# Six heads' softmax denominators by ScalarE, and other order around the masked layers, in a four-layer graph attention kernel

## The diff under test

Heads 5, 7, 9, 11, 13 and 15 (of 0 to 15) are direct: ScalarE adds the source score to a row of target scores with a leaky ReLU (`Prelu`) and takes `Exp` with a running sum, for each of the eight blocks, in place of eight signs; their sign sums on TensorE are gone. The row comes from HBM as a second set of rows beside the exponentials. The values of a direct head are scaled by VectorE in one operation instead of eight by ScalarE. The squares of the second mask come in heads 1 to 4 instead of 1 to 8. In the first map the 22 small products of weights and score vectors stand between the tiles, and the second map's source row ahead of the counts of neighbours. In layers 2 and 3 the layernorm, the turn and the values of the next batch go in halves, the values are scaled by ScalarE tile by tile (`late_values`) instead of by VectorE in one, and tiles and products stand in another order.

```diff
+LATE_VALUES = (LAST_HEAD + 2, LAST_HEAD + 3, LAST_HEAD + 4)
+HALVED_NORMS = ((2, 1), (3, 0), (3, 1))
...
+DIRECT = tuple(FIRST_HEAD + i for i in (5, 7, 9, 11, 13, 15))
+SIGN_HEADS = HEAD_MAPS - len(DIRECT)
+
+
+
+DEN_BLOCKS = {False: (0, 0, 3), True: (3, 5, T)}
+
+DEN_ROW_AFTER = {4: 1, 6: 2, 8: 3, 10: 4, 12: 5}
+
+
+SQUARES_AT = {1: (0, 2), 2: (2, 3), 3: (3, 6), 4: (6, 8)}
+
+
+def is_direct(m):
+    return m in DIRECT
+
+
+def sign_index(m):
+
+    return m - FIRST_HEAD - sum(d < m for d in DIRECT)
...
+            def spread_den_row(d):
+
+                b, hd = batch_of(DIRECT[d]), head_of(DIRECT[d])
+                if d < 2:
+                    sp.wait_ge(cols_done, d + 1)
+                else:
+                    sp.wait_ge(direct_den, T * (d - 1 if d in (2, 3) else d))
+                sp.dma_start(den_row(d), row_exps_d[b, 1, hd:hd + 1].to_broadcast([P, N])).then_inc(den_row_in[d % 2], 16)
...
+            def half_norm(layer, b, half):
+
+                l, ts = norm_index(layer, b), slice(TH * half, TH * half + TH)
+                row_stats(layer, b, half)
+                dve.wait_ge(stats_done, 2 * l + half + 1)
+                for it in range(T)[ts]:
+                    last = nc.vector.bn_aggr(mom[:, l, it, :], stats[:, it, :])
+                if half == 0:
+                    last.then_inc(half_moments, 1)
+                    dve.wait_ge(half_moments, HALVED_NORMS.index((layer, b)) + 1)
+                else:
+                    last.then_inc(moments_done, 1)
+                    dve.wait_ge(moments_done, l + 1)
+                    nc.vector.tensor_scalar(var_eps[:, l], mom[:, l, :, 1], EPS, None, ALU.add).then_inc(var_ready, 1)
+                if layer == 2:
+                    dve.wait_ge(head_v_ready, sign_index(FIRST_HEAD + H * (b + 1)))
+                nc.vector.tensor_tensor(h[:, b, ts], x[:, b, ts], mom[:, l, ts, 0:1].to_broadcast([P, TH, D]),
+                                        ALU.subtract).then_inc(centred, 1)
+
+            def late_factor(m):
+
+                l = norm_index(masked_layer(m), batch_of(m))
+                wait_for(dve, late_value, T * LATE_VALUES.index(m))
+                dve.wait_ge(u_ready, masked_index(m) + 1)
+                nc.vector.tensor_tensor(factor[:], v[:, m % 2, :, D], rstd[:, l], ALU.mult).then_inc(factor_ready, 1)
...
+                if is_direct(m):
+                    d = DIRECT.index(m)
+                    dve.wait_ge(direct_den, T * (d + 1))
+                    nc.vector.tensor_scalar(minus_den[:], dens_direct[:, d % 2], -2.0, None, ALU.mult).then_inc(head_den, 1)
+                    scale_from_den(m)
+                    return
...
+            def direct_values(m):
+
+                b, hd = batch_of(m), head_of(m)
+                dve.wait_ge(exps_ready, b + 1)
+                dve.wait_ge(h_ready, b + 1)
+                dve.wait_ge(tile_used, T * (m - 1))
+                nc.vector.tensor_tensor(v[:, m % 2, :, 0:D], h[:, b], batch_cols[:, b, U, :, hd].unsqueeze(2).to_broadcast([P, T, D]),
+                                        ALU.mult).then_inc(direct_v_ready, 1)
...
+                nc.vector.tensor_copy(head_r[:, 1].rearrange("p h t -> p t h"), args[:, 0])
+                nc.vector.tensor_scalar(row_bias[:, b], tops[:], T_MAX, -SHIFT, ALU.min, ALU.add)
+                nc.vector.tensor_scalar(den_bias[:, b], tops[:], T_MAX, -SLOPE, ALU.min, ALU.mult).then_inc(den_args, 1)
...
+                    if k == T - 1 and is_direct(m + 1):
+                        direct_values(m + 1)
...
             for half in range(2):
                 weigh_last(half)
-                row_stats(2, 1, half)
-            row_moments(2, 1)
-            centre(2, 1)
+                half_norm(2, 1, half)
+            tile(l2_a, 6)
             prepare(l2_b)
             exponents(masked_index(l2_b))
-            scale_values(l2_b)
+            tile(l2_a, 7)
+            late_factor(l2_b)
...
+            def late_values(m, lo, hi):
+
+                act.wait_ge(factor_ready, masked_index(m) + 1)
+                act.wait_ge(v_copied, masked_index(m) + 1)
+                act.wait_ge(tile_used, T * (m - 1))
+                for jt in range(lo, hi):
+                    nc.scalar.activation(v[:, m % 2, jt, 0:D], v_raw[:, jt], ACT.Copy,
+                                         scale=factor[:, jt:jt + 1]).then_inc(late_value, 1)
...
+            def leaky_row(m, it):
+
+                b, hd, d = batch_of(m), head_of(m), DIRECT.index(m)
+                if it == 0:
+                    act.wait_ge(den_row_in[d % 2], 16 * (d // 2 + 1))
+                    act.wait_ge(den_args, b + 1)
+                wait_for(act, direct_den, T * d + it - 1)
+                nc.scalar.activation(leaky_pair[it % 2], den_row(d), ACT.Prelu, bias=row_bias[:, b, it, hd:hd + 1],
+                                     alpha=SLOPE).then_inc(leaky_made, 1)
+
+            def sum_exps(m, it):
+
+                b, hd, d = batch_of(m), head_of(m), DIRECT.index(m)
+                if it == 0 and d >= 2:
+                    act.wait_ge(head_den, DIRECT[d - 2] - FIRST_HEAD + 1)
+                act.wait_ge(leaky_made, T * d + it + 1)
+                nc.scalar.activation(leaky_pair[it % 2], leaky_pair[it % 2], ACT.Exp, bias=den_bias[:, b, it, hd:hd + 1],
+                                     accum_out=dens_direct[:, d % 2, it:it + 1]).then_inc(direct_den, 1)
+
+            def direct_dens(m, lo, hi):
+
+                for it in range(lo, hi):
+                    leaky_row(m, it)
+                    if it > lo:
+                        sum_exps(m, it - 1)
+                sum_exps(m, hi - 1)
...
+                early, done, late = DEN_BLOCKS[is_direct(m)]
+                if is_direct(m):
+                    direct_dens(m, early, done)
+                else:
+                    for k in range(TH):
+                        signs(m, k)
                 if m > FIRST_HEAD + 1:
                     tanh(m - 2)
                 if m == LAST_HEAD - 1:
                     exps(LAST_HEAD + 1)
-                for k in range(TH, T):
-                    signs(m, k)
-                if m < LAST_HEAD:
+                if is_direct(m):
+                    direct_dens(m, done, late)
+                else:
+                    for k in range(TH, T):
+                        signs(m, k)
+                if m < LAST_HEAD and not is_direct(m + 1):
                     scale_head_values(m + 1)
+                if is_direct(m + 1):
+                    direct_dens(m + 1, 0, DEN_BLOCKS[False][2])
...
+                for jt in range(*SQUARES_AT.get(m - FIRST_HEAD, (0, 0))):
+                    square_piece(jt)
...
+            products(0, 0, range(TH))
             mean(0)
+            products(0, 0, range(TH, T))
             products(0, 1)
             products(0, 2)
 
             pe.wait_ge(row_ready, 2)
             turn_half(0, 1, 0)
-            keep_warm(8, spare_ps)
+            layer_scores()
+            head_scores(0, 2)
             products(0, 3)
             values_half(1, 0)
             turn_half(0, 1, 1)
+            head_scores(2, 4)
             products(0, 4)
             values_half(1, 1)
+            head_scores(4, 6)
             spread_max(1)
+            head_scores(6, H)
+            products(0, 5)
+            source_row(1)
 
             pe.wait_ge(v_copied, B)
             for jt in range(T):
                 pe.wait_ge(gt_made, jt + 1)
                 count_neighbours(0, jt)
-            products(0, 5)
             mean(1)
             products(0, 6)
             for half in range(2):
                 spread_empty(0, half)
-            source_row(1)
             add_empty(0)
             products(0, T - 1)
-            layer_scores()
-            head_scores(0, 1)
-            products(1, 0)
-            head_scores(1, 3)
-            products(1, 1)
-            head_scores(3, 6)
-            products(1, 2)
-            head_scores(6, H)
+            for k in range(3):
...
+                products(1, k)
 
             pe.wait_ge(acc_read, 2)
+            pe.wait_ge(wa_copied, 2)
...
-                    if k == SIGNS_AT.get(m, SIGNS_MOSTLY_AT):
+                    if k == SIGNS_AT.get(m, SIGNS_MOSTLY_AT) and not is_direct(m):
...
             products(l2_a, 0)
+            project(LAST_HEAD, 0, TH)
             products(l2_a, 1)
-            project(LAST_HEAD)
+            project(LAST_HEAD, TH, T)
             products(l2_a, 2)
-            products(l2_a, 3)
-            products(l2_a, 4)
 
             pe.wait_ge(row_ready, 2 * row_step(l2_a))
             pe.wait_ge(tanh_ready, 2 * HEAD_MAPS)
-            turn(2, 1)
-            values(l2_b)
+            turn_half(2, 1, 0)
+            products(l2_a, 3, range(TH))
+            values_half(l2_b, 0)
+            turn_half(2, 1, 1)
+            products(l2_a, 3, range(TH, T))
+            values_half(l2_b, 1)
             spread_max(l2_b)
-            products(l2_a, 5)
+            products(l2_a, 4)
```

(123 more changed lines are left out.)

60 lines of the change are left out of this document (32 added, 28 removed).

## The computation

```python
def layer0(h, adj, W, a):            # 2 and 3 alike; 2 ends in elu; W turned in 2 and 3
    Wh = h @ W
    e = leaky_relu(Wh @ a[:F][:, None] + (Wh @ a[F:])[None, :], 0.2)
    return softmax(where(adj > 0, e, NEG_BIG)) @ Wh

def layer1(x, adj, W, a, avg_w, avg_b):       # for each of 8 heads
    hW = x @ W[hd]
    e = softmax(leaky_relu(s1[:, None] + s2[None, :], 0.2))
    att = where(adj > 0, e, -9e15)
    return sum(avg_w[hd] * sigmoid(att @ hW)) + avg_b

for layer in range(4):
    x = x + layer(relu(layernorm(x)), adj)
```

## Baseline

| | |
|---|---|
| median of 3 runs | 439.02 us (438.72 to 440.08) |
| profiled execution | 440.54 us, span of its slowest core 438.7 us |
| granted clock of the cores | 0.994 to 1.000 |
| PE busy | 423.2 us (96%) |
| DVE busy | 372.5 us (85%) |
| ACT busy | 264.7 us (60%) |
| POOL busy | 69.0 us (16%) |
| chain that ended last | PE 82%, DVE 9%, issue 2%, ACT 1% |

### Profiler output for the unedited kernel

One profiled execution on the slowest core, in us unless ns is written; L12 is line 12 of the kernel. 1 busy time (PEld: TensorE's weight loads), 2 busy tenths in 40 slices (PEclk: granted clock), 3 DMA queues, 4 the chain that ended last, 5 costly groups with the idle time before them and its releaser, 6 DMA issues.

```text
span 438.7 us, 7113 instructions; the slowest of 8 cores (435.0 to 438.7 us)
## 1 busy us (share of the span) xinstructions
PE 423.2 (96%) x2711; PEld 274.1 (62%) x2711; DVE 372.5 (85%) x641; ACT 264.7 (60%) x420; POOL 69.0 (16%) x78
## 2 busy tenths in 40 slices
PE   7989899999999999999999999999999899998996
PEld 7879874445545545454554554555545488988896
DVE  4796989899888998687898998888989796989694
ACT  1846459599888778585866857868577013333300
POOL 2063150200000500000000200000500002635250
PEclk9999999999999999999999999999999999999899
DMA  5950011021130220301303023032011200000011
GB/s 153 274 188 2 1 38 63 0 96 44 55 96 5 94 93 5 99 30 68 94 3 96 4 96 97 0 96 90 9 49 31 67 2 0 1 2 0 1 49 48
DMA packets 9265, 24.58 MB, mean 56 GB/s; under 512 B 2320, under 2 KB 3088, under 8 KB 9232
## 3 DMA queue, kind: packets, MB, share of 16 engines
q1 hardware_dynamic: 9088, 24.13, 17.1%
q10 hardware_dynamic: 144, 0.01, 0.0%
HBM read 22.95 MB, written 1.18 MB: 55 GB/s over the span
## 4 chain that ended last, share of the span: by engine, by line
PE 82%; DVE 9%; issue 2%; ACT 1%; DVEq 0%
PE ps L1489 49%; PE ps L1497 13%; PE ps L1620 7%; PE ps L1604 3%; PE ps L1583 3%; DVE tiles L723 3%; PE ps L1385 2%; PE ps L1361 1%; DVE x_all L749 1%; PE ps L1417 1%; DVE stats L547 1%; PE ps L1399 1%; PE ps L1510 0%; PE ps L1459 0%; ACT h_t L1042 0%
## 5 line engine op out<-in xcount | busy, mean ns | idle before, releaser
L1489 PE MATMUL ps<-tiles,v 128*128 128x512 f32 x512 | 229.4, 596 | 0.0
L723 DVE SCALAR_TENSOR_TENSOR tiles<-r_row,batch_cols,mask_gt 128x1024 f32<-128x1024 f32 x127 | 159.6, 1285 | 26.1 <-PE ps L1489 26.1
L1489 PEld LDWEIGHTS ps<-tiles,v 128*128 128x128 f32 x512 | 93.8, 190 | 105.3 <-issue 102.2
L1216 ACT ACTIVATE sign<-r_row,batch_cols 128x1024 bf16<-128x1024 f32 x128 | 136.4, 1140 | 30.2 <-PE ps L1604 28.6
L1497 PE MATMUL ps<-v,tiles 128*128 128x129 f32 x768 | 91.6, 277 | 1.9 <-DVE tiles L723 1.6
L1497 PEld LDWEIGHTS ps<-v,tiles 128*128 128x128 f32 x768 | 88.1, 192 | 4.4 <-issue 3.4
L436 POOL TENSOR_TENSOR rstd<-var_eps,minus_half 128x8 f32<-128x8 f32 x8 | 17.2, 2150 | 196.1 <-DVE var_eps L558 174.4
L1224 ACT ACTIVATE z<-ps 128x1024 f32<-128x1024 f32 x15 | 15.4, 1025 | 35.6 <-issue 24.1
L1204 ACT ACTIVATE v<-h,batch_cols 128x128 f32<-128x128 f32 x120 | 36.7, 392 | 0.0
L1620 PEld LDWEIGHTS ps<-w_heads,work_t 128*128 128x128 f32 x256 | 30.8, 192 | 9.5 <-issue 9.5
L723 DVE SCALAR_TENSOR_TENSOR tiles<-r_row,q,mask_gt 128x1024 f32<-128x1024 f32 x28 | 35.8, 1305 | 0.4
(11 more groups left out here) (167 smaller groups left out, 346.4 us busy)
## 6 DMA issues: line engine op xcount, KB each, us to landing
scale_row<-scales_d SPq DMA_DIRECT2D x16, 512.0 KB, 4.1
r_row<-row_exps_d SPq DMA_DIRECT2D x15, 512.0 KB, 4.9
tiles<-adj_t_in SPq DMA_DIRECT2D x7, 512.0 KB, 10.9
scales_d<-scale_t SPq DMA_DIRECT2D x64, 1.0 KB
out<-x_all SPq DMA_DIRECT2D x4, 256.0 KB, 2.0
x_all<-x_in SPq DMA_DIRECT2D x2, 256.0 KB, 4.5
work_t<-adj_t_in SPq DMA_DIRECT2D x1, 512.0 KB, 4.7
x_all<-x_in SPq DMA_DIRECT2D x1, 512.0 KB, 9.6
```

Source lines behind the costliest of these rows:

```text
L723: nc.vector.scalar_tensor_tensor(tiles[:, k, :], r_row[:, m % ROWS, :], q_j, mask[:, k, :], ALU.max, ALU.mult).then_inc(tile_ready, 1)
L1216: nc.scalar.activation(sign[:, k, :], r_row[:, m % ROWS, :], ACT.Sign, bias=batch_cols[:, b, MINUS_Q, k, hd:hd + 1]).then_inc(sign_ready, 1)
L1489: last = nc.tensor.matmul(acc_t(m, half), v[:, m % 2, k, 0:D], tiles[:, k, half * HALF:(half + 1) * HALF], start=(k == 0), stop=(k == T - 1))
```

## Timing with the edit

Change in run time: -2.2%.

| | before | after |
|---|---|---|
| median | 439.1 us (438.72 to 440.08, 4 runs) | 429.62 us (429.22 to 430.08, 4 runs) |
| ratio | | 0.9782, 95% interval 0.9766 to 0.9798 |
| spans of the 8 cores | 435.0 to 438.7 us, mean 436.7 | 425.6 to 427.3 us, mean 426.7 |
| granted clock of the cores | 0.994 to 1.000 | 0.999 to 1.000 |
| PE / DVE / ACT busy | 423.2 / 372.5 / 264.7 us | 412.9 / 370.8 / 311.3 us |

The account below looks back on a forecast made before the run. The prediction took TensorE to bound the 16 heads and summed 439.0 - 5.9 (sign sums) + 1.0 (late signs) - 1.5 (first layer) - 1.5 (tail) = 431.1 us; it predicted 431.0 us, range 427.0 to 436.0.

Parts of the forecast that it names:

- 6 x 0.98 = 5.9 us of sign sums: Six direct heads: their sign sums leave TensorE, all of it on the path, 5.9 us gained.
- ScalarE would just fit: Heads 5 to 15: 36 us more on ScalarE, about what is free; two neighbouring heads need some 32 of about 35 us.
- the way to 450 us: Direct heads: passes 0.3 us dearer than a sign give ScalarE 29 us more, TensorE waits, about 450 us; slower 0.09.
- About 1 us lost to late signs: Heads, with ScalarE's added work: late signs expected to cost about 1 us.
- VectorE stays level: Direct heads: VectorE takes a values operation of about 1.2 us and loses about as much turning and summing.
- First layer, 1.5 us forecast: First layer: score vectors placed in pauses and the second map's row sooner give 1.5 us; TensorE idles 1.2 us there.
- Tail, 1.5 us forecast: Tail, 400 to 420 us: TensorE idles 2.4 us waiting for the last batch's layernorm; halves should give 1.5 us.

## Looking back

### Why the prediction held, and where its steps did not

The kernel was forecast at 431.0 us and took 429.6 us; the forecast was a gain of 8.0 us, and 9.5 came.

- **The main cause: TensorE time taken out of heads that TensorE bounds.** The forecast took 6 x 0.98 = 5.9 us of sign sums off the path, because TensorE was busy for 40.00 of 40 us in both stretches of heads that it read. Right. With the direct heads undone the kernel took 435.46 us, and with them kept but 32 matmuls of the same size, whose result nobody reads, added to each it took 435.26 us: 5.8 and 5.6 us above 429.62. That is about six tenths of the gain.
- **ScalarE would just fit.** Right: a leaky pass measured 1.14 us and an exponential 1.135 us, as much as a sign, and the read of its sum 0.19 us. ScalarE's busy time is 311.3 us, 40 more than with no direct heads (271.4), where 36 were forecast. It filled its pauses (39.90 of 40 us at one place) and stretched nothing that was measured; the way to 450 us, passes dearer by 0.3 us, did not come.
- **About 1 us lost to late signs.** This term was too large and its reason wrong. TensorE pauses for 1.2 us of 200 with direct heads and for 0.5 without, 0.7 more, and the gain of the heads falls short of 5.9 us by at most 0.4. With the leaky passes left out, 50 us less on ScalarE, TensorE still waited for VectorE's `work_t` three times, 1.3 us in all, and the time from head 0 to the end was no shorter. That VectorE stays level held: it is busy for 370.8 us with direct heads and for 369.9 without. But the heads are shorter, so the same work fills more of them (179.0 of 200 us against 174.2), and with bare matmuls added in place of the sign sums the waits for `work_t` fall from 1.1 to 0.5 us. That the shorter heads make `work_t` late is argued from this; which of VectorE's operations does it was not tried.
- **First layer, 1.5 us forecast.** Mis-sized: head 0 starts 3.0 us sooner (59.3 instead of 62.3 us, mean of the cores). The forecast read the 1.2 us of TensorE's idle time as what could be won. It missed that VectorE stood still for 3.3 us, waiting for the second map's row, and then did that map's first tiles ahead of the residual that the turn waits for. The turn (the eight transposes that the heads of a batch wait for) begins at 46.5 us instead of 48.5. With the row put back late it begins at 48.8 us, so moving the score vectors alone gains nothing there. With the score vectors put back between the second map's products it begins at 48.6 us; of these 2.1 us, 1.0 is the place of two copies in that edit, and 1.1 is TensorE, which is next to hold the turn. By this the early row alone would give some 0.9 of the 2.0 us, an estimate from these runs. The other 1.0 of the 3.0 us lies between the turn and head 0 (12.8 instead of 13.8 us), where a tile now stands ahead of the maxima for which VectorE waited 1.0 us and TensorE 0.8 us after it; no run undoes this alone, but the two kernels with the row or the score vectors put back keep it. The kernel with the late row took 433.5 us and that with the score vectors back 430.95 us, 3.9 and 1.3 us more; the former holds a clock dip of its own, and these two do not add up to the 3.0.
- **Tail, 1.5 us forecast.** The size is right, 1.6 us with the old order put back (431.2 us), but in part by luck, as the reason is only half: the order alone gives 0.8 us on cores at full clock. The rest is the clock. Before, four of eight cores ran from 400 to 415 us at a mean of 0.89, behind a wait of 1.7 us and shorter ones; from head 0 to the end they took 375.1 us and the others 373.5, and the slowest core, which sets the time, was one of them. In the profiled execution after, none does. Outside the profile it is rarer, not gone: the slowest core had a mean clock of 0.995 or 0.996 in ten of fourteen executions of the kernel before, and in one of four after. The forecast had the row with 0.91 in hand and did not use it.

The parts close on the mean spans of the cores: 3.0 in the first layer, 5.5 in the heads and 1.4 in the tail make 9.9 of 10.0 us. The profiled slowest cores differ by more (438.7 and 427.3 us), as the core shown of before has the dip. On the mean spans the heads gave 0.6 us more than forecast (5.5 against 5.9 less 1.0) and the first layer 1.5 us more; both errors go the same way, and none cancelled another.

In the run with the late row TensorE idled for 3.62 us and its granted clock fell from 1.00 to 0.50. The Trainium skill ("TensorE: Matmul & The Clock Gate", "Part 1: The HAM clock gate") says that TensorE's clock has two levels, 1.2 and 2.4 GHz, and is set by how busy the engine has been; the 0.50 behind this idle time agrees.

### What to carry to other kernels

Where one engine is busy in every slice, price a change by what it takes from that engine and ask of the others only whether they still fit: 40 us more on ScalarE cost nothing measurable, 5.9 us less on TensorE gave 5.5 to 5.8. Check the replacement by putting bare work of the same size back on the bound engine. In stretches with pauses look for the idle time of the engine that feeds the bound one, and for what would hold it next: moving the score vectors gained nothing at the turn as long as the row came late. And read the clock of every core, since on eight cores the slowest decides, and work that seems to be in the way may also be what keeps the clock up, as the late row without the score vectors behind it suggests.

### What the runs showed that I had not expected

- The same program, with the same 12.6 us of TensorE work in 15 us, ran on some cores at a mean clock of 0.89 and on others at 1.00 in one launch (4 of 8 before, 3 of 8 with the tail's old order), and cost each such core 1.5 to 1.6 us. Which cores it hits was not found out.
- Moving 2.1 us of TensorE work (the score vectors) out of a stretch while the second map's row stayed late made things worse than before: the wait grew from 1.16 to 3.62 us, the clock went to 0.50 on the traced core, and head 0 started 1.3 us later than in the kernel before (63.6 against 62.3 us), though the turn began at nearly the same time (50.12 and 49.95 us on the traced cores).
- The accumulator's read shows as 0.19 us a piece, but the next pass started 0.09 us behind it at the soonest (at 283.81 us behind a read at 283.72, in the timeline of ScalarE after), so half of it overlaps.
